# A causal attention and feed-forward block on eight cores: staging, load order, query tiles and the last norm rearranged

## What was changed

There are seven staging buffers in place of three, two of which come into use late, and each fold issues the next load into its own buffer; one fold stands behind each value eviction. Chunk 0's keys, then chunk 1's keys, come ahead of the values of both; x has a third buffer; the loads' order and gates are changed to match. The single query tiles have WQ as the stationary operand (four 128-column results, bias on ScalarE) and need no transpose. In the attention part the first transposes of the probabilities come ahead of other matmuls, the statistics are apart from the projection's evictions, the key biases are split early, the natural WK is loaded later, and scores against chunks 6 and 7 come last in their tile. At the end, the last tile's last quarter is computed in 320 and 192 columns, and the last two tiles' norms use ScalarE too.

```diff
-    xch = [sb("xch0", [CT, 512], BF16, 32), sb("xch1", [CT, 512], BF16, 48)]
-    stg = [sb("stg%d" % i, [4, 512], F32, 168 + 8 * i) for i in range(3)]
+    xch = [sb("xch%d" % i, [CT, 512], BF16, kb) for i, kb in enumerate((32, 48, 128))]
+    XB = [0, 1, 2, 1, 0, 1, 0, 1]
+
+
+    stg = [sb("stg%d" % i, [4, 512], F32, kb) for i, kb in enumerate((168, 176, 184, 112, 120, 0, 8))]
...
-    cuts0 = [0, 2, 4, 8, 12, 14, 16]
+    cuts0 = [0, 4, 8, 12, 14, 16]
     for p, (lo, hi) in enumerate(zip(cuts0, cuts0[1:])):
         load_piece(wk, wkd, lo, hi, "wk%d" % p, t_wk)
         load_piece(xch[0], xT[0], lo, hi, "xa%d" % p, t_x[0])
-        load_piece(wv, wvd, lo, hi, "wv%d" % p, t_wv)
-    load_x(1, [t_wk[14]])
+    load_x(1, [t_wk[8]])
+    for p in range(4):
+        load_piece(wv, wvd, 4 * p, 4 * p + 4, "wv%d" % p, t_wv, [t_x[0][15]])
+    load_x(2, [t_wv[7]])
...
-    const("bqr", stg[0][:], bqr.unsqueeze(0).broadcast_to([128, 4, DQ]), [t_x[1][15]])
-    for nm, dst, src in (("bq16", bq16[:], bqd), ("idb", idb[:], idbd), ("msk", msk[:], mskd),
+    const("bq16", bq16[:], bqd, [t_x[1][15]])
...
+    todo = [(wqd[i], t_wq, i, wqs[:, i, :]) for i in range(CT)]
+    todo += [(prd[i % 4, i // 4], t_pj, i, pjs[:, i % 4, (i // 4) * 512:(i // 4 + 1) * 512])
+             for i in range(16)]
+    staged = []
+    use = [True, True, True, True, True, False, False]
+
+    def stage(b, gate=None):
...
+        b, tl, table, i, dst = staged.pop(0)
         t1 = P.ve(lambda e: e.tensor_add(stg[b][:, 0:2, :], stg[b][:, 0:2, :], stg[b][:, 2:4, :]),
                   [tl])
         t_stg[b] = table[i] = P.ve(
             lambda e: e.tensor_add(dst, stg[b][:, 0, :], stg[b][:, 1, :]), [t1])
-        return b
-
-    n_wq = n_pj = 0
-
-    def stage_wq(b, gate=None):
-        nonlocal n_wq
-        i = n_wq
-        n_wq += 1
-        stage(wqd[i], t_wq, i, wqs[:, i, :], b, gate)
-
-    def stage_pj(b):
-        nonlocal n_pj
-        i = n_pj
-        n_pj += 1
-        g, c = i % 4, i // 4
-        stage(prd[g, c], t_pj, i, pjs[:, g, c * 512:(c + 1) * 512], b)
-
-    def folds_wq(n):
+        stage(b)
+
+    def folds(n):
         for _ in range(n):
-            b = fold()
-            if n_wq < CT:
-                stage_wq(b)
-            else:
-                stage_pj(b)
-
-    def folds_pj(n):
-        for _ in range(n):
-            b = fold()
-
-            if n_pj < 16 and b < 2:
-                stage_pj(b)
+            fold()
+
+    def retire(*bufs):
+        for b in bufs:
+            use[b] = False
...
+    def k_outer(j, cuts, b0):
+
+        for lo, hi in zip(cuts, cuts[1:]):
             for dq in range(4):
                 for ct in range(lo, hi):
-                    tm = mm_k(0, dq, ct, dq, [t_wk[ct], t_x[0][ct]], ct == CT - 1)
+                    tm = mm_k(j, dq, ct, b0 + dq, [t_wk[ct], t_x[j][ct]], ct == CT - 1)
                 if hi == CT:
-                    evac_k(0, dq, dq, tm)
+                    evac_k(j, dq, b0 + dq, tm)
...
+    def v_outer(j, b0):
+        for lo in range(0, CT, 4):
             for sv in range(4):
-                for ct in range(lo, hi):
-                    tm = mm_v(0, sv, ct, 4 + sv, [t_wv[ct]], ct == CT - 1)
-                if hi == CT:
-                    evac_v(0, sv, 4 + sv, tm)
-        t_kv[0] = tm
-        own_copy(0)
+                for ct in range(lo, lo + 4):
+                    tm = mm_v(j, sv, ct, b0 + sv, [t_wv[ct], bf[b0 + sv] if ct == 0 else None],
+                              ct == CT - 1)
+                if lo + 4 == CT:
+                    evac_v(j, sv, b0 + sv, tm)
+        t_kv[j] = tm
+        own_copy(j)
...
     def q_tile(i, bk):
-        src = xown4[i - 4][:] if i < 6 else xch[i % 2][:, :, 0:128]
-        for ct in range(CT):
-            tm = P.pe(lambda e, ct=ct: e.matmul(
-                bank[bk][:], src[:, ct, :], wqs[:, ct, :],
-                start=(ct == 0), stop=(ct == CT - 1)),
-                [bf[bk], t_wq[CT - 1], t_own[5]] if ct == 0 else (), ct == CT - 1)
+        src = xown4[i - 4][:] if i < 6 else xch[XB[i]][:, :, 0:128]
+        for dq in range(4):
+            for ct in range(CT):
+                tm = P.pe(lambda e, ct=ct, dq=dq: e.matmul(
+                    bank[bk][:, dq * 128:(dq + 1) * 128], wqs[:, ct, dq * 128:(dq + 1) * 128],
+                    src[:, ct, :], start=(ct == 0), stop=(ct == CT - 1)),
+                    [bf[bk], t_wq[CT - 1], t_own[5]] if ct == 0 and dq == 0 else (),
+                    ct == CT - 1 and dq == 3)
         if i > 5:
             t_kv[i] = tm
-        t_qn[i] = bf[bk] = P.ve(lambda e: e.tensor_add(qn[:], bank[bk][:], bqb[:]),
-                                [tm, t_bqb, t_qn_free])
-
-    def q_turn(i, bk):
-        nonlocal t_qn_free
         for dq in range(4):
-            tm = P.pe(lambda e, dq=dq: e.transpose(
-                bankb[bk][:, dq * 128:(dq + 1) * 128], qn[:, dq * 128:(dq + 1) * 128],
-                idb[:]), [bf[bk], t_qn[i], t_c["idb"]] if dq == 0 else (), dq == 3)
-        t_qn_free = tm
-        t_qT[i] = bf[bk] = P.se(lambda e: e.activation(
-            out=qT[:, :, i * 128:(i + 1) * 128],
-            in_=bankb[bk][:, 0:512].rearrange("p (d t) -> p d t", d=4), func=AF.Copy), [tm])
-
-    kv_first()
-    stage_wq(1, t_x[1][15])
-    stage_wq(2)
+            t_qT[i] = bf[bk] = P.se(lambda e, dq=dq: e.activation(
+                out=qT[:, dq, i * 128:(i + 1) * 128], in_=bank[bk][:, dq * 128:(dq + 1) * 128],
+                func=AF.Identity, bias=bqc[:, dq:dq + 1]), [tm, t_bqc])
...
+    k_outer(0, cuts0, 0)
+    k_outer(1, [0, 4, 8, 12, 16], 4)
+    v_outer(0, 0)
+    for b in range(5):
+        stage(b, t_wv[15])
+
+    t_bqc = P.ve(lambda e: e.tensor_reduce(bqc[:], bq16[:], axis=AX.X, op=OP.add), [t_c["bq16"]])
     t_wkn = None
     for j in range(1, HI):
-        if j < 5:
-            load_x(j + 1, [t_kv[j - 1], t_own[j - 1]])
-        if j == 1:
-            k_outer(j)
-        else:
+        if 1 < j < 5:
+            u = (None, None, 1, 0, 3)[j]
+            load_x(j + 1, [t_kv[u], t_own[u]])
+        if j > 1:
             for dq in range(4):
                 k_group(j, dq, dq)
         tk = t_kT[j][3]
-        for sv in range(4):
-            v_group(j, sv, 4 + sv)
-        own_copy(j)
+        if j == 3:
+            retire(3)
+        if j == 4:
+            retire(4)
+        if j == 5:
+            retire(2)
+            use[5] = use[6] = True
+            stage(5, tk)
+            stage(6, tk)
         if j == 1:
-            t = P.ve(lambda e: e.tensor_add(stg[0][:, 0:2, :], stg[0][:, 0:2, :], stg[0][:, 2:4, :]),
-                     [t_c["bqr"]])
-
-            t_bqc = P.ve(lambda e: e.tensor_reduce(bqc[:], bq16[:], axis=AX.X, op=OP.add),
-                         [t_c["bq16"]])
-            t_bqb = t_stg[0] = P.ve(
-                lambda e: e.tensor_add(bqb[:], stg[0][:, 0, :], stg[0][:, 1, :]), [t])
-            stage_wq(0)
-        if j < 5:
-            folds_wq([0, 3, 4, 4, 5][j])
+            v_outer(1, 4)
+            folds(4)
+        else:
+            for sv in range(4):
+                v_group(j, sv, 4 + sv)
+                if j < 5 or sv < 3:
+                    folds(1)
+            own_copy(j)
         if j == 5:
             load_x(6, [t_kv[4], t_own[4], t_wq[14]])
             load_x(7, [t_kv[5], t_own[5]])
-            t_wkn = [P.dma("gpsimd", lambda e, h=h: e.dma_start(
-                out=wkn[:, 2 * h:2 * h + 2, :], in_=wknd[:, 2 * h:2 * h + 2, :]), "wkn%d" % h, [tk])
-                for h in range(2)]
             q_batch()
             q_tile(5, 5)
+            folds(1)
...
+    t1 = P.ve(lambda e: e.tensor_copy(bkh[:, :, 0], bkc[:]), [t_c["bkc"]])
+    t_bkh = P.ve(lambda e: e.tensor_sub(bkh[:, :, 1], bkc[:], bkh[:, :, 0]), [t1])
...
-        for c in range(i, -1, -1):
+        for c in [c for c in range(i, -1, -1) if c < HI] + [c for c in range(i, -1, -1) if c >= HI]:
...
+    turned = {}
+
+    def turn_ahead(i):
+
+        turned[i] = [turn_p(i, c) for c in range(i, max(i - 3, -1), -1)]
+
     def values(i, hooks=None):
         hooks = hooks or {}
         cs = list(range(i, -1, -1))
-        ready = {}
+        ready = dict(enumerate(turned.get(i, [])))
...
+            if m < len(cs) and m not in ready:
                 ready[m] = turn_p(i, cs[m])
...
+        t_y[i][c] = ty
+
+    def stats(i, cols):
+        b, h = buf1[place[i]], place[i] % 2
+        for c in cols:
+            ts = P.ve(lambda e, c=c: e.bn_stats(out=st[:, h, c, :], in_=y1[b][:, c * 512:(c + 1) * 512]),
+                      [t_y[i][c]])
+        if cols[-1] == 3:
...
-    q_turn(5, 5)
-    folds_pj(1)
     scores(3)
     softmax(3)
-    folds_pj(1)
+    folds(1)
     q_tile(4, 1)
-    folds_pj(1)
+    folds(1)
+    turn_ahead(3)
     v_group(6, 1, 0)
-    folds_pj(1)
+    folds(1)
     values(3)
     scores(2)
     softmax(2)
-    folds_pj(1)
-    q_turn(4, 5)
...
+    t_wkn = [P.dma("gpsimd", lambda e, h=h: e.dma_start(
```

(184 more changed lines are left out.)

20 lines of the change are left out of this document (1 added, 19 removed).

## The computation

```python
def _L0_attn_ref(x, WQ, bQ, WK, bK, WV, bV, proj):
    Q = x @ WQ.T + bQ
    K = (x @ WK.T + bK).reshape(b, t, NG, HS)      # NG = 4, HS = 128
    V = (x @ WV.T + bV).reshape(b, t, NG, HS)
    K = jnp.tile(K, (1, 1, R, 1)).reshape(b, t, NH * HS)   # R = 4, NH = 16
    V = jnp.tile(V, (1, 1, R, 1)).reshape(b, t, NH * HS)
    scores = jnp.einsum('btd,bsd->bts', Q, K)
    scores = jnp.where(causal[None], -jnp.inf, scores)
    attn = jax.nn.softmax(scores, axis=-1) / jnp.sqrt(jnp.float32(HS))
    Z = jnp.einsum('bts,bsd->btd', attn, V)
    return Z @ proj

def _L0_ffn_ref(x, gate_w, up_w, down_w, gate_s, up_s, down_s):   # ternary weights, 5632 inner
    g = jnp.einsum('th,ih->ti', xf, gate_w) * gate_s
    u = jnp.einsum('th,ih->ti', xf, up_w) * up_s
    hdn = jax.nn.silu(g) * u
    return jnp.einsum('ti,hi->th', hdn, down_w) * down_s

x = _layernorm(x + _L0_attn_ref(...), axis=-1)
x = _layernorm(x + _L0_ffn_ref(...), axis=-1)
```

## The kernel as it stood

| | us |
|---|---|
| median of 3 runs (1313.97 to 1315.76) | 1314.69 |
| the profiled execution's own time | 1313.23 |
| its span, slowest core | 1311.4 |
| spans of the eight cores | 1304.0 to 1311.4 |
| TensorE matmul busy (96% of the span) | 1262.5 |
| VectorE busy | 336.3 |
| ScalarE busy | 167.3 |

### Its profile

How to read it: one execution, slowest core, us unless ns; L and a number is a source line. 1 busy time by engine, 2 the same in 40 slices (tenths; PEclk the granted TensorE clock), 3 DMA queues, 4 the chain that set the end, 5 groups by cost and what they waited for, 6 DMA issues and landing times.

```text
span 1311.4 us, 14730 instructions; the slowest of 8 cores (1304.0 to 1311.4 us)
## 1 busy us (share of the span) xinstructions
PE 1262.5 (96%) x5980; PEld 581.7 (44%) x6100; DVE 336.3 (26%) x535; ACT 167.3 (13%) x247; POOL 74.2 (6%) x142
## 2 busy tenths in 40 slices
PE   5799999989999999999999999999999999999997
PEld 2344444454444444444444444444444444444443
DVE  0024343666776011101110111011100031040435
ACT  0110002214556110111011101110110000000000
POOL 3100000000000000001000000000000000000000
PEclk9999999999999999999999999999999999999999
DMA  9899989642964444354983443433403446464544
GB/s 142 129 228 230 231 249 202 222 179 104 217 209 147 86 87 86 64 96 74 164 147 65 76 85 65 86 75 66 94 2 106 73 78 145 73 145 79 99 135 192
DMA packets 34321, 165.01 MB, mean 126 GB/s; under 512 B 4048, under 2 KB 4176, under 8 KB 20944
## 3 DMA queue, kind: packets, MB, share of 16 engines
q0 software_dynamic: 19872, 94.38, 42.1%
q1 hardware_dynamic: 14384, 69.69, 14.8%
HBM read 241.65 MB, written 16.78 MB: 197 GB/s over the span
## 4 chain that ended last, share of the span: by engine, by line
PE 91%; DMA 4%; DVE 2%; issue 2%; POOL 1%; ACT 0%; DVEq 0%; ACTq 0%; POOLq 0%
PE pb L695 46%; PE pb L870 23%; PE pb L307 7%; PE pb L302 5%; DMA wk<-wkd 3%; PE pb L578 2%; PE pb L511 2%; PE pb L620 1%; PE pb L353 1%; PE pb L371 1%; DMA xch<-xT 1%; PE pb L517 1%; PE pb L461 1%; PE pb L557 0%; DVE y L624 0%
## 5 line engine op out<-in xcount | busy, mean ns | idle before, releaser
L695 PE MATMUL pb<-x1T,gu 128*128 128x512 bf16 x2758 | 605.7, 379 | 3.2
L695 PEld LDWEIGHTS pb<-x1T,gu 128*128 128x128 bf16 x2816 | 275.3, 98 | 331.4 <-issue 0.3
L870 PE MATMUL pb<-dT,hT 128*128 128x512 bf16 x1380 | 302.7, 379 | 1.9 <-DVE hT L713 0.4
L870 PEld LDWEIGHTS pb<-dT,hT 128*128 128x128 bf16 x1408 | 137.7, 98 | 166.8 <-issue 0.9
L713 DVE SCALAR_TENSOR_TENSOR hT<-pb,usc,sil 128x512 bf16<-128x512 f32 x88 | 66.0, 750 | 515.7 <-PE pb L695 515.7
L707 ACT ACTIVATE sil<-pb,gsc 128x512 f32<-128x512 f32 x88 | 60.5, 687 | 513.0 <-PE pb L695 512.9
L307 PE MATMUL pb<-wv,xch 128*128 128x512 bf16 x501 | 114.7, 383 | 0.6
L302 PE MATMUL pb<-xch,wk 128*128 128x512 bf16 x377 | 88.4, 391 | 22.1 <-DMA xch<-xT 21.6
L891 DVE SCALAR_TENSOR_TENSOR y<-pb,dsb 128x512 f32<-128x512 f32 x32 | 22.1, 691 | 217.1 <-PE pb L870 216.9
L307 PEld LDWEIGHTS pb<-wv,xch 128*128 128x128 bf16 x512 | 50.3, 99 | 61.2 <-issue 3.3
L302 PEld LDWEIGHTS pb<-xch,wk 128*128 128x128 bf16 x384 | 37.9, 100 | 70.4 <-issue 28.9
(11 more groups left out here) (89 smaller groups left out, 434.0 us busy)
## 6 DMA issues: line engine op xcount, KB each, us to landing
gu<-gud POOLq DMA_DIRECT2D x46, 1024.0 KB, 8.4
dT<-dnd POOLq DMA_DIRECT2D x44, 512.0 KB, 5.0
stg<-wqd SPq DMA_DIRECT2D x16, 1024.0 KB, 15.3
stg<-prd SPq DMA_DIRECT2D x16, 1024.0 KB, 6.1
xch<-xT POOLq DMA_DIRECT2D x30, 512.0 KB, 16.8
y<-xq SPq DMA_DIRECT2D x8, 1024.0 KB, 7.1
x1fd<-y SPq DMA_DIRECT2D x8, 1024.0 KB, 6.5
x1r<-x1fd SPq DMA_DIRECT2D x4, 2048.0 KB, 14.9
```

Of the source, the lines that this page charges most:

```text
L695: tm = P.pe(lambda e, ct=ct: e.matmul(bank[bk][:], gu[s][:, w, ct, :], x1T[tch][:, ct, :], start=(ct == 0), stop=(ct == CT - 1)), [tg, bf[ ...
L870: return P.pe(lambda e: e.matmul(bank[tt][:], hT[tt // 4][:, it, (tt % 4) * 128:(tt % 4 + 1) * 128], dT[s % 8][:, it % 4, :], start=(it == ...
```

## Timing with the edit

The kernel needs nearly the same time, 0.27% more.

The changed kernel took 1318.29 us (median) against 1314.69 us before: a ratio of 1.0027, with a 95% interval of 1.0016 to 1.0038. It is slower by some 0.3%, where 1304 us was forecast. The slowest core's span in the profiled execution went from 1311.4 to 1316.3 us. Executions whose cores were disturbed are left out of all ratios and of the times of the experiments.

A forecast was written before the change was run, and what follows sets the result against it. It took loading to bound the first 60 us, then TensorE up to the feed-forward part, and a serial VectorE chain behind the last matmul. Gains of 4 + 5 + 1.7 = 10.7 us off 1314.7 gave 1304 us, from 1298 to 1311.

The forecast's parts named there:

- 5 us in the attention part: Attention part: about half the remaining listed waits and 1.3 us for key biases go; query tiles give at most about 1 us.
- the listed waits of the attention part: TensorE's waits in four rows, 2.7 + 2.5 + 1.5 + 1.3 = 8.0 us; the 1.3 and about half the rest should go.
- The loading gain: First 60 us: gates open earlier, so about 5 us from the DMA dip, less 1 us for x's third chunk; net 4 us.
- a dip in the DMA engines' work: While loading, DMA share falls from 1.04 to 0.56 as x's second chunk waits for WK's last piece; worth about 5 us.
- The statement that the work left behind the last piece is not larger: Loading: TensorE can do both key chunks before WV is whole, leaving no more work behind the last piece than before.
- The competition of x with the staging loads: Loading: x's third chunk competes with five staging loads; 1 us taken off the gain.
- The tail: Behind the last matmul: three operations shorten by about 0.4 us each, last normalization by some 0.8; net 1.7 us.
- The counter-case: x's third chunk and the natural WK both land late, stopping TensorE some 8 us each: 1320 us; slower had chance 0.06.

## Afterwards

### Why the prediction was wrong

The forecast was 1304 us, from gains of 4 us while loading, 5 us in the attention part and 1.7 us at the end. Measured were 1318.3 us against 1314.7.

**The main cause: two new waits behind VectorE.** The changed kernel puts two things where VectorE, which came to them only behind other work in its queue, holds TensorE up. The transposes of tile 2's probabilities, put ahead, need the PSUM bank that tile 3's transposed z is still in, and VectorE copies that out only behind a value eviction and a fold: 2.6 to 2.8 us on every core. And the last fold stands ahead of the copy of tile 0's z, while its load comes late: 5.4 to 8.3 us. Without the early transposes of tile 2, and with the last fold behind the query-key products, the kernel took 0.9996 of the time before (0.9986 to 1.0005), in place of 1.0027 (1.0016 to 1.0038). Mending these two takes back the whole loss, about 4 us of 1315. Each mended alone gave about half of it: with the last fold alone moved behind the query-key products 1.0010 (0.9999 to 1.0021), and without the early transposes alone two times near 1316.3 us, about 1.0008 of the time before on that occasion. The interval of the first overlaps that of the changed kernel and the second has none, so how the loss divides between the two is only roughly known.

**The step that failed: taking off the listed waits of the attention part and booking no new ones.** It was reckoned that about half of 6.7 us of listed waits (projection evictions, transposed probabilities, score evictions) would go, and 1.3 for the key biases with them. On the two slowest cores the stretch from the end of query tile 5 (211.6 us in both) to the query-key matmuls can be closed. Gone are waits of 1.6 for the transposed probabilities, 1.5 for score evictions, 1.3 for the key biases and 0.6 for the query copy, 5.0 us in all; that this equals the forecast for this part is in part luck, since the query copy was not in it. New are 8.3 + 2.8 = 11.1 us. The difference of 6.1 is close to what the stretch grew by (from 66.8 to 72.1, 5.3 us); the sixteen transposes that the query tiles no longer need are in the rest. Behind this stretch, the wait for the projection's evictions, which keeping the statistics apart was to shorten, grew from 2.7 to 3.2 us. That TensorE ran part of the 64 query-key matmuls at the lower clock (8.57 us in place of 7.15) was not reckoned with either, nor the sixteen value matmuls of 4.7 to 5.3 us in place of 3.6 on four cores. VectorE stood idle for 9.08 us before the last fold, and the copy of z came right behind that fold. The Trainium skill, on the page "TensorE: Matmul & The Clock Gate" (section "Architectural detail: the array is 16× 32×32, not 1× 128×128"), says that VectorE's queue is strictly first in, first out. The trace agrees.

**Why the last fold's load is late.** The two late staging buffers lie where the natural WK must go, so that load starts near 259.8 us, and the last staging load, from 266.1 us, shares the DMA engines with it and takes 13.9 us. With the last eight staging loads cut to a quarter of their bytes it still took 9.5 us, its last packet ending at 276.93 us and the natural WK's at 276.92; that kernel was at 1.0007 (0.9997 to 1.0017). With the natural WK loaded early the wait for the copy of z fell below 1 us with the fold left in its place, but then a fold 30 us earlier waited for its load (6.4 us), and the kernel was at 1.0009 (0.9999 to 1.0019). The Trainium skill's page "DMA: Bandwidth & Descriptors" (section "Issuing engines are not separate DMA queues") says that transfers issued by different engines run on the same sixteen DMA engines and interleave. These loads were issued by two engines and ended together, so the trace agrees.

**The loading gain was not there.** Four us were forecast from filling a dip in the DMA engines' work. The dip did go (share 1.04 in place of 0.56 from 40 to 50 us), but it was not worth 4 us. The statement that the work left behind the last piece is not larger was true and beside the point: with keys first, the second chunk of x landed at 38.2 us with 192 of 256 matmuls still to do, 41.6 us of TensorE's time, so that chunk 1's values were done at 79.8 us (median) against 80.5, and TensorE's waits for x sum to 20.9 us on the slowest core against 21.6. The 0.7 us were lost again at chunk 3's keys, which waited 1.1 to 2.2 us for x behind the staging loads and, on the slowest core alone, ran partly at the lower clock (13.07 us for 52 matmuls that took 11.38 on the others). The competition of x with the staging loads was booked at 1 us. With three staging buffers in place of five that wait went and another, of 2.7 us on the slowest core, came at chunk 5's keys: 1.0024 (1.0013 to 1.0035). From 60 to 125 us the DMA share is 1.01 to 1.04 on the slowest core.

**The attention part is no gain by itself.** On the loads and folds of before it took 1.0032 (1.0018 to 1.0046); some 2 us of that run's profile lie in the first loads, which this part does not touch. The wait for the transposed z comes with this part alone. A second new wait comes from the new order of scores: before, tile 7 began with 16 matmuls against chunk 7, and a wait of 1.2 us for the query-key copies; with the early chunks first, the evictions come at once and wait 3.7 us behind the two folds that stood there. The whole change moved those folds away; its last one makes the wait for the copy of z. Which of its remaining pieces bring something was not told apart.

**The tail was right in its operations and too large in sum.** From the last eviction to the last store's issue it took 4.4 us in place of 6.0 on the slowest cores, nearly the 1.7 reckoned. But from there to the end took 3.5 us in place of 2.7 with larger last stores, and the medians over the cores show 0.7 us won behind the start of the last matmul.

**The counter-case named the right load.** The prediction's way to a slower time had the third chunk of x and the natural WK both late, for 1320 us. The natural WK was: it held up the last fold in the changed kernel, and itself TensorE (0 to 5.0 us) once the fold was moved. The chunk that came late was the fourth, by some 2 us.

What stays open is how fast the kernel would be with the natural WK in time and no fold waiting for its load: every mended kernel had one or the other.

### What to carry to other kernels

When work is moved ahead on one engine, look at what its inputs and its buffers wait for at the new place: a transpose put ahead into a bank that another engine has yet to empty, or a fold that waits for a load, stops everything queued behind it. Waits in a list can be counted as gains only after the next thing that would hold the same instruction has been found; and where the DMA share is at 1, a load moved ahead is paid for by another load.

A wait on TensorE can cost more than its length, since the matmuls behind it may run at the lower clock: in the changed kernel 1.1 to 2.7 us more behind waits of 2.6 to 8.3 us, though on four cores nothing behind those of 2.6 to 2.8 us.

### What the runs showed of the hardware

A load of 256 KB on one queue, issued while 2 x 1 MB that are cast on the way were under way on another, took 9.5 us to land, and one of 1 MB 13.9 us: a quarter of the bytes took two thirds of the time, and in both cases the last packets of the two loads ended together (276.93 and 276.92 us; 279.54 us both). The median for 1 MB of proj in the changed kernel was 7.1 us.

Whether a wait lowers TensorE's clock differed between cores that run the same program: behind the same wait of 2.6 to 2.8 us, sixteen matmuls took 4.7 to 5.3 us on four cores and 3.6 us on the others. With only the last fold moved, the same wait was there and one core of eight was slowed (4.8 us).
